# Second cross attention: ScalarE copies the values before the row exponentials instead of after them

### What is the reference?

```python
def _L1_xattn_ref(q, k, v, Wq, bq, Wk, bk, Wv, bv, Wo, bo):   # q: layernorm(x); k, v: ctx (16 x 1024 x 256)
    H = 16
    DK = DIM // H
    qh = proj(q, Wq, bq)
    kh = proj(k, Wk, bk)
    vh = proj(v, Wv, bv)
    scores = jnp.einsum('bhqd,bhkd->bhqk', qh, kh) / np.sqrt(DK)
    a = jax.nn.softmax(scores, axis=-1)
    attn = jnp.einsum('bhqk,bhkd->bhqd', a, vh)
    concat = attn.transpose(0, 2, 1, 3).reshape(B, S, DIM)
    return concat @ Wo.T + bo

x = x + _L1_xattn_ref(_layernorm(x, axis=-1), ctx_1024, ctx_1024, ...)
x = x + _L1_attn_ref(_layernorm(x, axis=-1), ...)   # causal self attention
x = x + _L1_ffn_ref(_layernorm(x, axis=-1), ...)    # FP4 feed-forward
```

### Which lines change?

In each step of the second cross attention, ScalarE's copy of the values of step s + 2 moves from behind the row exponentials of step s (and behind the causal and feed-forward pieces of that step) to ahead of them. TensorE's order, VectorE's order and the first layer stay as they are.

```diff
             for s in range(STEPS):
                 if s >= 1:
                     ca.take_t(act, s - 1)
+                if s + 2 < STEPS:
+                    ca.take_v(act, s + 2)
                 ca.exponentials(act, s)
                 for t in tile_at(s, 3):
                     sa.take_latents(act, t)
...
                     sa.take_heads(act, t)
                 for t in tile_at(s, 17):
                     ff.take_latents(act, t)
-                if s + 2 < STEPS:
-                    ca.take_v(act, s + 2)
                 if 8 <= s + 4 < STEPS and (s + 4) // 4 not in early.BATCHES:
                     ca.take_k(act, s + 4)
                 for x in range(3):
```

### What did one profiled run look like?

The page is one execution under the profiler, slowest core; times in us unless marked ns, Lnnn a source line. Parts: engine busy times, 40 slices in busy tenths (PEclk is TensorE's granted clock), DMA queues, the critical chain, the costliest instruction groups (busy, mean ns, idle before and its releaser), DMA issues. The chain is left out here.

```text
span 1333.5 us, 31723 instructions
## 1 busy us (share of the span) xinstructions
PE 1218.8 (91%) x12656; PEld 890.7 (67%) x12658; DVE 947.6 (71%) x1529; ACT 857.2 (64%) x1373; POOL 672.6 (50%) x911
## 2 busy tenths in 40 slices
PE   6999999999999979897978999998889998988886
PEld 3677777677777765555646777676667676866654
DVE  3888787877778855674766877675856677757674
ACT  3777767777777744543655776777667676676331
POOL 1776575566566532330014455464645566755633
PEclk9999999999999979998989999999999999999898
DMA  4323212111323003002641021002011222000000
GB/s 162 102 61 101 85 57 78 57 57 57 94 75 128 1 10 111 1 1 67 208 127 43 33 65 59 29 33 65 33 53 36 65 65 65 34 2 1 5 9 20
DMA packets 32850, 78.44 MB, mean 59 GB/s; under 512 B 4416, under 2 KB 16448, under 8 KB 28480
## 3 DMA queue, kind: packets, MB, share of 16 engines
q1 hardware_dynamic: 32704, 76.42, 18.9%
HBM read 69.07 MB, written 7.34 MB: 57 GB/s over the span
## 5 line engine op out<-in xcount | busy, mean ns | idle before, releaser
L701 POOL TENSOR_TENSOR ca_fold<-ca_probT 128x512 f32<-128x512 f32 x128 | 164.0, 1281 | 213.4 <-ACT ca_probT L924 213.3
L933 ACT ACTIVATE ca_probT<-bank 128x512 f32<-128x512 f32 x256 | 139.8, 593 | 99.1 <-PE bank L830 97.7
L830 PE MATMUL bank<-ident,ca_prob 128*128 128x128 f32 x1024 | 144.6, 282 | 7.7 <-DVE ca_picked L1025 5.3
L799 PE MATMUL bank<-ca_kT,ca_q_blk 32*128 32x512 f32 x512 | 146.0, 646 | 4.9 <-ACT ca_prob L916 2.6
L807 PE MATMUL bank<-ca_q_blk,ca_kT 32*128 32x128 f32 x2048 | 150.1, 285 | 0.0
L924 ACT ACTIVATE ca_probT<-ca_probT 128x1024 f32<-128x1024 f32 x128 | 135.4, 1058 | 14.8 <-DVE ca_probT L1013 9.3
L743 PE MATMUL bank<-ca_ctxT,ca_wk 128*128 128x512 f32 x256 | 129.0, 603 | 9.0 <-DMA ca_bk<-in_L_xattn_bk 9.0
L759 PE MATMUL bank<-wv,ctxT 128*128 128x256 f32 x512 | 129.6, 382 | 0.9 <-ACT ca_probT L933 0.2
L830 PEld LDWEIGHTS bank<-ident,ca_prob 128*128 128x128 f32 x1024 | 110.0, 141 | 27.5 <-DVE ca_picked L1025 7.7
L845 PE MATMUL bank<-ca_probT,ca_v 128*32 128x128 f32 x4096 | 126.8, 276 | 1.3 <-ACT ca_v L906 1.3
L807 PEld LDWEIGHTS bank<-ca_q_blk,ca_kT 32*128 32x128 f32 x2048 | 125.6, 188 | 2.4 <-DVE ca_probT L1013 2.4
(11 more groups left out here) (324 smaller groups left out, 2555.6 us busy)
## 6 DMA issues: line engine op xcount, KB each, us to landing
ca_ctxT<-in_ctxT SPq DMA_DIRECT2D x16, 1024.0 KB, 5.4
ctxT<-in_ctxT SPq DMA_DIRECT2D x16, 1024.0 KB, 4.8
ca_mask_i<-in_mask SPq DMA_DIRECT2D x32, 256.0 KB, 6.3
ek_ctxT<-in_ctxT SPq DMA_DIRECT2D x12, 512.0 KB, 6.0
early_k<-ek_out SPq DMA_DIRECT2D x48, 128.0 KB, 3.4
ca_kT<-early_k SPq DMA_DIRECT2D x12, 512.0 KB, 5.9
ca_mask_col_i<-in_mask_keys SPq DMA_DIRECT2D x16, 256.0 KB, 6.5
lat<-in_x SPq DMA_DIRECT2D x1, 1024.0 KB, 4.8
```

The source lines that it names most:

```text
L701: pool.tensor_tensor(f[:, :, :], p[:, 0:4, :], p[:, 4:8, :], ALU.add).then_inc(self.fold_step, 1)
L799: mm = pe.matmul(self.core.bank[:, 2 + half, :], self.q_blk[rows, b % 2, u, :, :], self.kT[rows, b % 2, u, :], start=True, stop=True, tile ...
L830: tr = pe.transpose(self.core.bank[:, x, n * P:(n + 1) * P], self.prob[:, s % 2, (4 * h + n) * P:(4 * h + n + 1) * P], self.core.ident[:, :])
L933: self.banks.free(act.activation(self.probT[:, n % 2, 4 * h:4 * h + 4, 2 * (s % 2) + 1, :], self.core.bank[:, x, :].rearrange("p (n q) -> ...
```

### How long did it take before?

| what | value |
|---|---|
| median of 3 runs | 1339.17 us (1333.16 to 1341.5) |
| profiled execution: time, span | 1335.32 us, 1333.5 us |
| granted TensorE clock, mean | 0.982 of full speed |
| busy over the span | PE 91%, DVE 71%, PEld 67%, ACT 64%, POOL 50% |
| busy from 750 to 1050 us | PE 93 to 95 us of each 100, ACT 70 to 73 |
| busy from 1050 to 1250 us | PE 87 to 90 us of each 100, ACT 64 to 67 |
| row exponentials of the second cross attention (L916) | 64, from 711.5 to 1218.5 us, 1.11 us each |
| copies of the values there (L906) | 64, from 705.0 to 1206.0 us, 0.59 us each |
| table loads ahead of row exponentials, both layers | 15, of 1.28 us |

### What was predicted before the run?

TensorE was taken to set the pace in the second cross attention, about 94% busy, so only its waits for ScalarE count. The terms -10 + 6 + 4 + 5 gave +5 us: 1343 us, range 1329 to 1357.

### Faster or slower?

New time over old: 1.0063, so slower.

The change made the kernel slower by 0.63%: 1343.46 us median of 7 runs (1342.98 to 1346.18) against 1335.51 us for the kernel before (7 runs, 1331.16 to 1341.50), ratio 1.0063, 95% interval 1.0049 to 1.0078. The profiled execution took 1345.04 us, its span is 1343.2 us, and the mean granted clock of TensorE went from 0.982 to 0.976.

The account below looks back on a forecast made before the run.

Parts of the forecast that it names:

- The gain of TensorE's key projection: Second cross attention: copying first removes nearly all of the key projection's nine waits (9.6 us), gaining about 9 to 10 us.
- The causal softmax, which now begins later: Causal softmax steps: exponentials begin at 1170.65 instead of 1169.64, transposes start 1.0 us later; six steps cost 6 us.
- The copy of the causal latents, which also comes later: Seven causal latents steps: the latents' copy moves behind the row exponentials, 0.6 us each, costing 4 us.
- The table loads ahead of the row exponentials: About eight short steps without key projection: the 1.28 us load follows the copy, scores wait 0.6 us, costing 5 us.
- The rest, said to fall into slack: All remaining delay of the row exponentials: costs nothing, as the next scores come 2 to 3 us later.
- The way to a clear loss: Short and table-load steps: row exponentials gate scores by about 1 us, some 25 us, 1364 us; slower by over 1%: 0.16.

### Why the total was right and the sum behind it was not

The main cause of the loss is TensorE's clock: the change makes stalls of TensorE, new or longer, and behind six of them matmuls run at half clock. With unused transposes put into eleven of the stalls, ScalarE's order and waits unchanged, the kernel took 1336.15 us instead of 1343.46, and the 64 steps of the cross attention 506.82 us instead of 515.94 (506.17 before the change). So 9.1 of the 9.8 us that the steps lost are clock. Only 0.65 us is left of everything else that the change moves: its gain and its stalls very nearly cancel.

The prediction said 1343 us and the median is 1343.46, but the sum behind it failed: it priced each new stall at its own length and put what the clock does behind it at nothing, and it held that whatever it did not price falls into slack. That the total came so near is luck, twice over. The forecast started from 1339.17 us, the median of the three runs known then; seven runs give 1335.51, so the start was 3.7 us too high. Its change was about 4 us from there, where 7.95 us were measured. And the terms were off in both directions. Point by point, with the traces of before and of the kernel with the stalls filled, in which the 64 steps lose no clock:

- **The gain of TensorE's key projection, forecast 9 to 10 us.** The mechanism was right: the projection waited 9.6 us for the copy behind the causal heads and other pieces, and does not wait for it any more. The gain was somewhat larger: the five steps that hold both causal heads and a key projection gained 6.7 us, and four of the steps behind them 4.1 us. Step 50, with causal heads and no key projection, gained 1.35 us as well; there the product of probabilities and values had stood 1.3 us for the copy.
- **The causal softmax, which now begins later, forecast 6 us.** Right in mechanism, 4.7 us in size: four of the six steps lost 0.84 or 0.85 us, the others 0.41 and 0.90.
- **The copy of the causal latents, which also comes later, forecast 4 us.** Mis-sized, and misread in part: before the change TensorE stood for this copy in four of the seven steps (1.8 us in all), not in each. In the other three, where it has a key projection or a query projection to do ahead of the causal projections, the loss was 0.62 us as estimated, but the next step gave 0.3 to 0.6 us back, so that these three cost 0.6 us in all. In the four it was 1.47 or 1.48 us, 5.9 us together: there TensorE has no projection left to do between that of the values and the causal ones.
- **The table loads ahead of the row exponentials, forecast 5 us in about eight short steps without a key projection.** The load did move behind the copy (in the kernel after, at 960.47 us, right after a copy that began at 959.86), but the term nearly vanished. Step 31 lost 1.04 us, and step 32 gave 1.03 back; step 55 lost 0.68, and step 56 gave 0.67 back; three of the eight lost nothing, and step 12 kept a loss of 0.49 us.
- **The rest, said to fall into slack.** It did in most steps, but not in the first ones, where the row exponentials hold up the next scores: steps 0 to 4 lost 1.5 us.
- **The clock, not in the sum.** 9.1 us, more than any other loss.

So the terms of -10, +6, +4 and +5 us, +5 in all, stood for +0.65 us of gain and stalls together and +9.1 us of clock.

Why the row exponentials start later was right in mechanism. The order before lets ScalarE do them as soon as the row maximum is there; the order after puts them behind a bank that TensorE fills about 1 us later. With that wait alone, and the copy left where it was, the kernel took 1345.79 us; in the four steps with causal latents and no other projection the wait made 0.92 or 0.93 of the 1.48 us, the copy the rest. The steps divide by whether TensorE has keys to project: with the stalls filled, the 36 steps with a key projection gained 9.0 us together and the others lost 9.6. With the copy ahead only in those 36 steps the kernel took 1330.27 us, 5 us faster than before (ratio 0.9964, 0.9951 to 0.9977).

The way to a clear loss that the prediction named, scores gated by about 1 us in all short steps, some 25 us, showed only in part: the scores' waits for the row exponentials rose from 2.6 to 10.3 us.

### What carries over to other kernels?

An engine that does its work in order should do first what is ready first: the copy helped where another product was waiting for its bank, and cost where it made ready work stand behind a bank that was still being filled. Decide such an order for each kind of step: with the early copy in the steps with a key projection alone, the kernel took 1330.27 us, less than with either uniform order (1335.22 and 1343.46 us). Even there the gain lies in the five steps with causal heads and four of the steps behind them, 10.8 us in all; the five with the causal softmax lost 0.4 to 0.85 us each. An early copy in those nine steps alone was not tried. And price a new stall of TensorE twice, by its length and by what the granted clock does behind it; here the second was 9.1 us and the first, net of the gain, 0.65 us.

### What did the hardware show that was not expected?

A stall of about 2 us could slow what came behind it, and did not always. In the kernel after, behind 2.01 us of idle time in step 45, the four matmuls of the value projection of the causal attention took 1.06 us; behind 2.01 us in step 61 they took 0.61 us. In the kernel with the early copy in the key steps only, the mean granted clock fell to 0.83 for 10 us around step 4, behind a stall of 0.81 us; behind the same 0.81 us it stayed at 1.00 in the kernel before, and the four steps ahead had taken the same times in both. With transposes in the stalls none of the six stretches of lowered clock was left. So the stalls bring such stretches about, but a stall alone does not settle it; what decides was not isolated here. Between runs of one kernel the time goes with the granted clock too: with the copy directly behind the row exponentials it took 1331.50 us at a mean of 0.986 and 1339.15 us at 0.978.

The Trainium skill, page "TensorE: Matmul & The Clock Gate", section "What's actually happening", says that a gate sets the clock by how busy the engine has lately been, and names two settings for it, 1.2 and 2.4 GHz. The trace agrees: means such as 0.91 lie between, but the same four matmuls took either 0.61 or 1.06 us, in a stretch at 1.00 or in one at 0.50, and unused transposes in the stalls were enough to keep the clock at 1.00.
